# Layer norm on pairs of row tiles, and blockwise quantization in interleaved jobs

### What does this kernel compute?

```python
xn = _layernorm(x, axis=-1)                       # 1024 columns
s = _L0_attn_ref(xn, gain, w_q, w_k, w_v, w_o)    # scores over the head dim
g = _silu(_L0_ffn_ref(xn, w_gate, w_up, w_down))
x = x + s * g
xn = _layernorm(x, axis=-1)
s = _L1_attn_ref(xn, Wq, bq, Wk, bk, Wv, bv, Wo, bo)
g = _silu(_L1_ffn_ref(xn, weight))
x = x + s * g
...
def fp4_quant_dequant(x):                         # on xn, on h and on the weights
    xb = x.reshape(..., -1, 16)
    scale = maximum(max(abs(xb), axis=-1, keepdims=True) / 6.0, 1e-12)
    xn = xb / scale
    idx = searchsorted(_MID, abs(xn))
    q = _GRID[idx] * sign(xn) * scale
def _L0_ffn_ref(x, w_gate, w_up, w_down):         # fp4_linear quantizes both operands
    h = silu(fp4_linear(x, w_gate)) * fp4_linear(x, w_up)   # 2816 columns
    return fp4_linear(h, w_down)
```

### What does the change do?

The quantization is rewritten as `fp4_quant_multi`, which takes a list of jobs and issues each of its 20 steps for all jobs before the next step; `fp4_quant` calls it with one job. `emit_p1b_up` gives it the two halves of a tile as two jobs, each with its own temporaries. `emit_p0` and `emit_p2a` load, normalize and store two tiles at once, as 128 x 2048, every second iteration, and the projections follow four tiles behind instead of two. The norm's new form `ln_tile2` squares on VectorE instead of ScalarE, and subtracts and scales in two operations with broadcast operands instead of one with two scalars per partition. In `emit_p0` the pair is quantized as one 128 x 2048 job with one set of temporaries.

```diff
@@ -376,30 +376,36 @@
 
 
 
+def fp4_quant_multi(P, jobs, tag="q"):
+    def each(fn):
+        for i, (ob, x, t) in enumerate(jobs):
+            fn(i, ob, x, t)
+    each(lambda i, ob, x, t: red(P, t["bm"], x, ALU.max, absval=True,
+         src_fn=lambda ap: ap.rearrange("p (g b) -> p g b", b=16), tag=f"{tag}.bm{i}"))
+    each(lambda i, ob, x, t: ts(P, t["bm"], t["bm"], 1.0 / 6.0, 1e-12,
+         ALU.mult, ALU.max, tag=f"{tag}.s{i}"))
+    each(lambda i, ob, x, t: recip(P, t["rs"], t["bm"], tag=f"{tag}.rs{i}"))
+    each(lambda i, ob, x, t: gbm(P, t["w"], x, t["rs"], 16, tag=f"{tag}.w{i}"))
+    each(lambda i, ob, x, t: act(P, t["A"], t["w"], AF.Abs, scale=2.0, tag=f"{tag}.a2{i}"))
+    each(lambda i, ob, x, t: ts(P, t["A"], t["A"], MAGIC, -MAGIC, ALU.add, ALU.add, tag=f"{tag}.r1{i}"))
+    each(lambda i, ob, x, t: ts(P, t["A"], t["A"], 0.5, 2.0, ALU.mult, ALU.min, tag=f"{tag}.t1{i}"))
+    each(lambda i, ob, x, t: act(P, t["B"], t["w"], AF.Abs, tag=f"{tag}.a1{i}"))
+    each(lambda i, ob, x, t: ts(P, t["B"], t["B"], MAGIC, -MAGIC, ALU.add, ALU.add, tag=f"{tag}.r2{i}"))
+    each(lambda i, ob, x, t: ts(P, t["B"], t["B"], -2.0, 0.0, ALU.add, ALU.max, tag=f"{tag}.t2{i}"))
+    each(lambda i, ob, x, t: ts(P, t["B"], t["B"], 2.0, None, ALU.min, tag=f"{tag}.t2b{i}"))
+    each(lambda i, ob, x, t: act(P, t["C"], t["w"], AF.Abs, scale=0.5, tag=f"{tag}.a5{i}"))
+    each(lambda i, ob, x, t: ts(P, t["C"], t["C"], MAGIC, -MAGIC, ALU.add, ALU.add, tag=f"{tag}.r3{i}"))
+    each(lambda i, ob, x, t: ts(P, t["C"], t["C"], -2.0, 0.0, ALU.add, ALU.max, tag=f"{tag}.t4{i}"))
+    each(lambda i, ob, x, t: ts(P, t["C"], t["C"], 2.0, None, ALU.mult, tag=f"{tag}.t4b{i}"))
+    each(lambda i, ob, x, t: act(P, t["D"], t["w"], AF.Sign, tag=f"{tag}.sg{i}"))
+    each(lambda i, ob, x, t: tt(P, t["A"], t["A"], t["B"], ALU.add, eng="gpsimd", tag=f"{tag}.u1{i}"))
+    each(lambda i, ob, x, t: tt(P, t["A"], t["A"], t["C"], ALU.add, eng="gpsimd", tag=f"{tag}.u2{i}"))
+    each(lambda i, ob, x, t: tt(P, t["A"], t["A"], t["D"], ALU.mult, eng="gpsimd", tag=f"{tag}.sx{i}"))
+    each(lambda i, ob, x, t: gbm(P, ob, t["A"], t["bm"], 16, tag=f"{tag}.o{i}"))
+
+
 def fp4_quant(P, out_bf, x, tmp, tag="q"):
...
+    fp4_quant_multi(P, [(out_bf, x, tmp)], tag=tag)
 
 
 
@@ -609,6 +615,24 @@
             copy(P, dv, wt[b], eng="vector", tag=f"{tag}.cp{c}")
 
 
+def ln_tile2(P, x2, sqbuf, f, tag):
+    m2 = f.take(2)
+    ss = f.take(2)
+    var = f.take(2)
+    g3 = lambda ap: ap.rearrange("p (g b) -> p g b", b=D)
+    red(P, m2, x2, ALU.add, src_fn=g3, tag=tag + ".mu")
+    tt(P, sqbuf, x2, x2, ALU.mult, tag=tag + ".sq")
+    red(P, ss, sqbuf, ALU.add, src_fn=g3, tag=tag + ".ss")
+    ts(P, m2, m2, 1.0 / D, None, ALU.mult, tag=tag + ".m")
+    tt(P, var, m2, m2, ALU.mult, tag=tag + ".m2")
+    ts(P, ss, ss, 1.0 / D, 1e-5, ALU.mult, ALU.add, tag=tag + ".v")
+    tt(P, ss, ss, var, ALU.subtract, tag=tag + ".ve")
+    act(P, var, ss, AF.Sqrt, tag=tag + ".sd")
+    recip(P, var, var, tag=tag + ".rs")
+    gbm(P, x2, x2, m2, D, op=ALU.subtract, tag=tag + ".apm")
+    gbm(P, x2, x2, var, D, op=ALU.mult, tag=tag + ".apr")
+
+
 def ln_tile(P, xn, xt, f, tag):
     mean = f.take(1)
     ssum = f.take(1)
@@ -642,35 +666,44 @@
 def emit_p0(ctx, wqT, wkT):
     P, io, sc, sb, pb = ctx["P"], ctx["io"], ctx["sc"], ctx["sb"], ctx["pb"]
     f = Alloc(sb["fpool"])
-    xt = [f.take(D) for _ in range(2)]
-    xnd = [f.take(D) for _ in range(2)]
-    qtmpd = [dict(w=f.take(D), A=f.take(D), B=f.take(D), C=f.take(D), D=f.take(D),
-                  bm=f.take(D // 16), rs=f.take(D // 16)) for _ in range(2)]
+    xt2 = [f.take(2 * D) for _ in range(2)]
+    qtmp2 = dict(w=f.take(2 * D), A=f.take(2 * D), B=f.take(2 * D),
+                 C=f.take(2 * D), D=f.take(2 * D),
+                 bm=f.take(2 * D // 16), rs=f.take(2 * D // 16))
     qfd = [f.take(D) for _ in range(2)]
     smalls = Alloc(sb["fpool"])
     smalls.off = f.off
-    mpn_off = f.off + D + 8
+    mpn_off = f.off + 64
     bb = Alloc(sb["bpool"])
-    xnb = bb.take(D)
-    xqb = bb.take(D)
+    xnb2 = bb.take(2 * D)
+    xqb2 = bb.take(2 * D)
     xnT = [bb.take(D) for _ in range(2)]
     qhd = [bb.take(D) for _ in range(2)]
     khd = [bb.take(D) for _ in range(2)]
 
-    lag = 2
+    lag = 4
     for i in range(NT + lag):
-        if i < NT:
-            b = i % 2
-            x_i = xt[b]
-            xn = xnd[b]
-            dma(P, "sync", x_i, sc_x_tile(io["x_in"], i), tag=f"p0.x{i}")
+        if i < NT and i % 2 == 0:
+            i2 = i // 2
+            b = i2 % 2
+            x2 = xt2[b]
+            dma(P, "sync", x2, io["x_in"][256 * i2:256 * (i2 + 1), 0:D],
+                tag=f"p0.x{i2}",
+                src_fn=lambda ap: ap.rearrange("(a p) c -> p a c", p=128))
             fs = Alloc(sb["fpool"]); fs.off = smalls.off
-            ln_tile(P, xn, x_i, fs, tag=f"p0.ln{i}")
-            dma(P, "gpsimd", sc_x_tile(sc["xn_tm"], i), xn, tag=f"p0.sxn{i}")
-            copy(P, xnb, xn, eng="scalar", tag=f"p0.cb{i}")
-            dma(P, "gpsimd", sc_x_tile(sc["xn_bf"], i), xnb, tag=f"p0.sxb{i}")
-            fp4_quant(P, xqb, xn, qtmpd[b], tag=f"p0.q{i}")
-            dma(P, "gpsimd", sc_x_tile(sc["xq"], i), xqb, tag=f"p0.sxq{i}")
+            ln_tile2(P, x2, qtmp2["A"], fs, tag=f"p0.ln{i2}")
+            dma(P, "gpsimd", sc["xn_tm"][256 * i2:256 * (i2 + 1), 0:D], x2,
+                tag=f"p0.sxn{i2}",
+                dst_fn=lambda ap: ap.rearrange("(a p) c -> p a c", p=128))
+            copy(P, xnb2, x2, eng="scalar", tag=f"p0.cb{i2}")
+            dma(P, "gpsimd", sc["xn_bf"][256 * i2:256 * (i2 + 1), 0:D], xnb2,
+                tag=f"p0.sxb{i2}",
+                dst_fn=lambda ap: ap.rearrange("(a p) c -> p a c", p=128))
+            fp4_quant(P, xqb2, x2, qtmp2, tag=f"p0.q{i2}")
+            dma(P, "gpsimd", sc["xq"][256 * i2:256 * (i2 + 1), 0:D], xqb2,
+                tag=f"p0.sxq{i2}",
+                dst_fn=lambda ap: ap.rearrange("(a p) c -> p a c", p=128))
+        j = i - lag
         j = i - lag
         if j < 0:
             continue
@@ -856,7 +889,6 @@
         bj = j % 2
         xT = xqT[bj]
         ht = h[bj]
-        qtmp = qtmpd[bj]
         hqb = hqd[bj]
         for ec in range(EC):
             dmat(P, "sync", xT.sub(0, 128, 128 * ec, 128 * (ec + 1)),
@@ -873,12 +905,13 @@
                    start=(ec == 0), stop=(ec == EC - 1), tag=f"p1u.mm{j}.{si}.{ec}")
             tt(P, ht.sub(0, 128, i0, i0 + nw), ht.sub(0, 128, i0, i0 + nw),
                pv, ALU.mult, tag=f"p1u.h{j}.{si}")
+        jobs = []
         for hf in range(2):
-            t = dict(qtmp)
+            t = dict(qtmpd[hf])
             t["w"] = ht.sub(0, 128, HB * hf, HB * (hf + 1))
-            fp4_quant(P, hqb.sub(0, 128, HB * hf, HB * (hf + 1)),
-                      ht.sub(0, 128, HB * hf, HB * (hf + 1)), t,
-                      tag=f"p1u.q{j}.{hf}")
+            jobs.append((hqb.sub(0, 128, HB * hf, HB * (hf + 1)),
+                         ht.sub(0, 128, HB * hf, HB * (hf + 1)), t))
+        fp4_quant_multi(P, jobs, tag=f"p1u.q{j}")
         dma(P, "gpsimd", sc_x_tile(sc["hq"], j), hqb, tag=f"p1u.st{j}")
 
 
@@ -918,22 +951,28 @@
 def emit_p2a(ctx, WqTs, WkTs):
     P, sc, sb, pb = ctx["P"], ctx["sc"], ctx["sb"], ctx["pb"]
     f = Alloc(sb["fpool"])
-    x1t = [f.take(D) for _ in range(2)]
-    xn1d = [f.take(D) for _ in range(2)]
+    x1t2 = [f.take(2 * D) for _ in range(2)]
+    sqb = f.take(2 * D)
     smalls = f.off
     bb = Alloc(sb["bpool"])
-    xnbd = [bb.take(D) for _ in range(2)]
+    xnb2 = bb.take(2 * D)
     xT = [bb.take(D) for _ in range(2)]
     qkd = [bb.take(D) for _ in range(2)]
-    lag = 2
+    lag = 4
     for i in range(NT + lag):
-        if i < NT:
-            b = i % 2
-            dma(P, "sync", x1t[b], sc_x_tile(sc["x1"], i), tag=f"p2.x{i}")
+        if i < NT and i % 2 == 0:
+            i2 = i // 2
+            b = i2 % 2
+            x2 = x1t2[b]
+            dma(P, "sync", x2, sc["x1"][256 * i2:256 * (i2 + 1), 0:D],
+                tag=f"p2.x{i2}",
+                src_fn=lambda ap: ap.rearrange("(a p) c -> p a c", p=128))
             fs = Alloc(sb["fpool"]); fs.off = smalls
-            ln_tile(P, xn1d[b], x1t[b], fs, tag=f"p2.ln{i}")
-            copy(P, xnbd[b], xn1d[b], eng="scalar", tag=f"p2.cb{i}")
-            dma(P, "gpsimd", sc_x_tile(sc["xn1_bf"], i), xnbd[b], tag=f"p2.sxb{i}")
+            ln_tile2(P, x2, sqb, fs, tag=f"p2.ln{i2}")
+            copy(P, xnb2, x2, eng="scalar", tag=f"p2.cb{i2}")
+            dma(P, "gpsimd", sc["xn1_bf"][256 * i2:256 * (i2 + 1), 0:D], xnb2,
+                tag=f"p2.sxb{i2}",
+                dst_fn=lambda ap: ap.rearrange("(a p) c -> p a c", p=128))
         j = i - lag
         if j < 0:
             continue
```

More of the change, by code:

```diff
@@ L375, in gbm @@
     return P.op(eng, fn, [src, small], [dst], tag)
-def fp4_quant(P, out_bf, x, tmp, tag="q"):
[L380 to L402, removed]
```

### Where does the old version spend its time?

How to read it: one execution, slowest core, us unless ns; L and a number is a source line. 1 busy time by engine, 2 the same in 40 slices (tenths; PEclk the granted TensorE clock), 3 DMA queues, 4 the chain that set the end, 5 groups by cost and what they waited for, 6 DMA issues and landing times.

```text
span 9884.0 us, 79222 instructions; the slowest of 8 cores (9844.2 to 9884.0 us)
## 1 busy us (share of the span) xinstructions
PE 4656.6 (47%) x17838; PEld 1645.1 (17%) x17838; DVE 4000.2 (40%) x5433; ACT 2369.0 (24%) x3591; POOL 1698.7 (17%) x1020
## 2 busy tenths in 40 slices
PE   1322225766232222222455546685656666666666
PEld 0111113422110000000111135330101111011101
DVE  4666436456645555555200135212232224222223
ACT  2333223333211111111000011112333331333332
POOL 2222223234423333333100001110000000000000
PEclk8666657766555555556566669785555556555555
DMA  4111143343231111111322234431000004000003
GB/s 110 58 54 54 34 117 97 98 141 125 79 89 40 40 40 41 44 42 41 77 76 80 76 116 111 107 96 31 11 12 14 9 9 131 9 14 12 9 14 121
DMA packets 681803, 612.15 MB, mean 62 GB/s; under 512 B 579068, under 2 KB 579708, under 8 KB 672134
## 3 DMA queue, kind: packets, MB, share of 16 engines
q1 hardware_dynamic: 623174, 369.29, 14.8%
q0 software_dynamic: 58176, 237.80, 6.7%
HBM read 269.87 MB, written 237.76 MB: 51 GB/s over the span
## 4 chain that ended last, share of the span: by engine, by line
DVE 28%; PE 27%; issue 12%; SPq 10%; ACT 8%; POOL 7%; DMA 6%; DVEq 1%; ACTq 0%; POOLq 0%
PE pb L352 27%; DVE fpool L290 10%; SPq L276 9%; POOL fpool L301 7%; ACT fpool L317 5%; DVE fpool L331 5%; DVE fpool L341 3%; DVE fpool L301 2%; DVE fpool L373 2%; ACT apool L317 2%; DVE fpool L289 1%; DVE bpool L373 1%; DVE fpool L346 1%; DMA qf<-bpool 1%; DVE apool L301 1%
## 5 line engine op out<-in xcount | busy, mean ns | idle before, releaser
L352 PE MATMUL pb<-wpool,bpool 128*128 128x512 bf16 (+1 forms) x7040 | 2123.9, 460 | 2573.0 <-DVE fpool L301 1451.6
L317 ACT ACTIVATE fpool<-fpool 128x1024 f32<-128x1024 f32 (+4 forms) x1073 | 1154.9, 1120 | 3725.1 <-DVE fpool L373 2275.2
L301 POOL TENSOR_TENSOR fpool<-fpool 128x1408 f32<-128x1408 f32 (+1 forms) x468 | 1352.6, 2890 | 2126.5 <-DVE fpool L289 2091.1
L352 PEld LDWEIGHTS pb<-wpool,bpool 128*128 128x128 bf16 x7040 | 784.5, 113 | 3884.9 <-issue 3652.4
L290 DVE TENSOR_SCALAR fpool<-fpool 128x1408 f32<-128x1408 f32 (+5 forms) x1316 | 1246.8, 958 | 340.7 <-ACT fpool L317 253.3
L352 PE MATMUL pb<-apool 128*65 128x512 bf16 (+7 forms) x2560 | 1091.3, 558 | 359.1 <-DVE apool L301 284.0
L317 ACT ACTIVATE apool<-pb 128x512 bf16<-128x512 f32 (+3 forms) x1280 | 669.8, 533 | 651.9 <-PE pb L352 642.1
L341 DVE COPY fpool<-pb 1x512 f32<-1x512 f32 (+1 forms) x512 | 341.3, 680 | 954.3 <-PE pb L352 953.3
L352 PE MATMUL pb<-bpool,wpool 128*128 128x128 bf16 x6144 | 478.8, 243 | 524.7 <-ACT bpool L338 179.2
L352 PE MATMUL pb<-fpool,ones_col 64*1 64x512 f32 x512 | 476.5, 1031 | 504.9 <-DVE fpool L301 322.9
L373 DVE TENSOR_TENSOR bpool<-fpool 128x1024 bf16<-128x1024 f32 (+1 forms) x220 | 301.5, 1371 | 971.2 <-POOL fpool L301 931.3
(11 more groups left out here) (67 smaller groups left out, 2140.7 us busy)
## 6 DMA issues: line engine op xcount, KB each, us to landing
gate_s<-fpool POOLq DMA_DIRECT2D x32, 1408.0 KB, 6.1
fpool<-gate_s SPq DMA_DIRECT2D x32, 1408.0 KB, 6.0
fpool<-x_in SPq DMA_DIRECT2D x64, 512.0 KB, 4.0
fpool<-x SPq DMA_DIRECT2D x64, 512.0 KB, 4.8
hq<-bpool POOLq DMA_DIRECT2D x32, 704.0 KB, 3.4
xn_tm<-fpool POOLq DMA_DIRECT2D x32, 512.0 KB, 5.1
xn_bf<-bpool POOLq DMA_DIRECT2D x64, 256.0 KB, 3.0
bpool<-xn_bf SPq DMA_TRANSPOSE x1024, 2.3
```

The source lines that it names most:

```text
L301: return e.tensor_tensor(dap, aap, bap, _op)
L317: return e.activation(_d.ap, _s.ap, _f, **kw)
L352: return e.matmul(_o.ap, _l.ap, _r.ap, start=_st, stop=_sp)
```

### What were the times without the change?

| What | Value |
|---|---|
| Time, median of 2 runs | 9902.38 us (9893.12 to 9911.64) |
| The profiled execution's own time | 9885.83 us |
| Its span on the slowest core | 9884.0 us (all cores: 9844.2 to 9884.0) |
| TensorE matmul busy | 4656.6 us (47%), 17838 instructions |
| VectorE busy | 4000.2 us (40%), 5433 instructions |
| ScalarE busy | 2369.0 us (24%), 3591 instructions |
| GpSimd busy | 1698.7 us (17%), 1020 instructions |
| Chain that ended last | VectorE 28%, TensorE 27%, issue 12%, SyncE's DMA queue 10%, ScalarE 8%, GpSimd 7% |

### Did it help?

New time over old: 1.0054, so slower.

The changed kernel takes 9940.96 us (median of 14 runs, 9931.78 to 9990.93) against 9892.33 us for the kernel before (13 runs). The ratio is 1.0054, with a 95% interval from 1.0039 to 1.0070: it is slower by about half a per cent, some 50 us.

The account below looks back on a forecast made before the run. The prediction took three stages to be paced by in-order VectorE work: 9902 + 165 (first stage) - 155 (up-projection) + 150 (layer 1 query and key) = 10062 us. It predicted 10060 us, 8 times in 10 between 9950 and 10150.

Parts of the forecast that it names:

- +165 us in the first stage: First stage, layer 0: longer norms and bare head norms less quantization savings, +10 us a pair over 16 pairs.
- -155 us in the up-projection: Up-projection: interleaving the two halves takes 5 us off a tile, over 32 tiles.
- +150 us in the layer 1 query and key stage: Layer 1 query and key: the pair's norm between evictions costs about +9.5 us a pair.
- I take 5 us off a tile: Up-projection: most of the first ScalarE wait and one output pass hidden, GpSimd passes still queue; -155 us over 32.
- one output pass as hidden behind GpSimd: Up-projection: interleaving hides one VectorE output pass of 1.62 us.
- VectorE's fast passes held while GpSimd's first sums run: Up-projection: VectorE's fast passes stay held during GpSimd's first sums, which limits the gain to 5 us a tile.
- the strongest way to a faster kernel: Up-projection: VectorE not held during the interleaved GpSimd sums, another 6 us a tile, 190 us: about 9870 us.
- longer norms: First stage: the paired norm takes about 13.4 us, against 2 x 3.7 to 4 before.
- the head norms of every second tile: First stage: scores, query matmuls, eviction and square no longer run under the next tile's quantization, bare at about 9 us.
- a little for the doubled quantization: First stage: quantizing a pair as one job saves only launches and latencies, perhaps 4 us a pair.
- the longer norm of a pair: Layer 1 query and key: norm between evictions grows from 3.7 to 13.4 us every second tile; TensorE fills only four banks.
- the other tile of the pair: Layer 1 query and key: the tile without a norm gains almost nothing, since its evictions go at TensorE's pace.

### Why the prediction missed its range

The measured outcome is a sum of two opposite effects, and the main cause of its being slower is the pairing. With the interleaved up-projection alone the kernel took 9668.07 us, 2.1% less than before; the two paired stages cost 2.7% on top of that, which leaves the changed kernel at 9940.96 us, 0.5% slower.

**Direction and structure: right.** The forecast was +165 us in the first stage, -155 us in the up-projection and +150 us in the layer 1 query and key stage, 10060 us in all and, 8 times in 10, at least 9950 us. The stages measured +152, -223 and +122 us. Of the 121 us between forecast and result, 68 lie in the up-projection, 28 in the layer 1 stage and 13 in the first stage; the kernel before itself measured 9892 us, 10 us below the 9902 us that the forecast started from.

**The failed step: "I take 5 us off a tile" of the up-projection.** It measured 7.0 us (6.6 to 7.1 over the eight cores), because the gaps between passes that depend on each other had no term. Of its three reasons one held: interleaving hides most of VectorE's wait for ScalarE, which was 1.63 us in each half before and is 0.63 us for both now. Two were wrong. It counted one output pass as hidden behind GpSimd, but that pass grew from 1.62 to 4.42 us, since it is held until GpSimd's last pass ends. It had VectorE's fast passes held while GpSimd's first sums run; in the changed kernel it is the other way about, and the first sum is held for 8.47 us. With the order changed so that VectorE is held again, the time stayed the same (ratio 1.0061 against 1.0054), so this was worth nothing either way; and the 6 us a tile that the prediction offered, if VectorE were not held, as the strongest way to a faster kernel did not come.

What paid beside the hidden wait were the closed gaps: from the reductions to the end of the first scaling a half took 4.62 us before, both take 7.63 us now, and a fast pass takes 0.82 us in a row instead of 0.92 us. Most of the gain lies in the front part of the quantization: with the back part, from VectorE's last three fast passes on, done one half after the other as before, some 154 of the 223 us stayed. How they divide among wait and gaps is read from the timeline and was not tried by itself.

**First stage, +165 us forecast, +152 us measured: right, with its reasons.** The forecast added longer norms and the head norms of every second tile, which stand with nothing beside them, and took off a little for the doubled quantization. Both costs were taken back by experiments, one at a time. With the norm's old form the stage gave back 77 us; with the next tile's matmuls issued ahead of the scores it gave back 140 us. By the timeline, both together exceed 152 us because the doubled quantization saves: 34.2 us a pair against some 38 us before, about 60 us over 16 pairs.

**Layer 1 query and key, +150 us forecast, +122 us measured: the sum nearly right, one reason missing.** The prediction put the loss down to the longer norm of a pair, during which TensorE can fill only four of its output banks, and to the other tile of the pair, which gains nothing because its evictions (the passes that copy matmul results out of the banks) then go at TensorE's pace. Both are in the trace: TensorE stands idle for 10.87 us at such a norm, and VectorE's wait for matmuls grew from 33 to 79 us. What the prediction had no term for is that this pace itself fell: the granted clock of the stage, as a share of full speed, went from 0.93 before to 0.81. So the form of the norm, by the prediction's own figures worth about 90 us (13.4 us a pair against some 7.7), did not come back in time: with the old form, on the same pairs, VectorE was busy for 86 us less, but the clock stayed at 0.79, VectorE's wait for matmuls rose to 92 us, and the stage gave back only 37 us (46 us on the mean of four cores). Spreading the norm over two iterations, on top of the old form, gave back another 69 us (57 us on that mean), with the clock at 0.89 and the wait at 48 us. The clock was not varied by itself, so how much of the 69 us it makes, and how much the gap alone, stays open.

### What carries over to other kernels?

Larger tiles in an in-order stage save launches, but they also bunch up the work that used to cover another engine's latency: look at what stands bare in the iteration that has lost its cover. Issuing the next tile's matmuls ahead of the last dependent step brought back 140 us here without a smaller tile. Interleaving two independent chains paid here through closed gaps and hidden waits; for VectorE's and GpSimd's passes like these, count the sum, not the longer of the two. And look at how long a shorter pass still leaves TensorE idle: the old norm took 86 us of VectorE's work out of the layer 1 stage, the clock stayed low, and the stage fell by only 37 us.

### What did the runs show of the hardware?

VectorE's fast passes and output passes of the quantization and GpSimd's sums exclude each other for the whole of a pass. GpSimd's first sum took 8.47 us behind six fast VectorE passes in a row; a VectorE output pass took 4.42 us behind GpSimd and 1.62 us alone; and six fast passes, six sums and two output passes took 26.5 us, where 26.6 us is their sum by estimate. The Trainium skill's page "SBUF — State Buffer", section "SBUF: two separate sides", describes it as an exclusive lock on a shared pair of ports, taken by whoever starts first for the whole instruction. The trace agrees as far as one pass goes, with the 4.42 us. Which engine comes next depends on the neighbours: when consecutive VectorE passes are independent of each other, GpSimd gets in only after the last of them (8.47 us); when each depends on the one before, GpSimd gets in between (8.21 us for two sums, and VectorE's two passes take 4.64 us).

TensorE's granted clock fell after a long wait. In the changed kernel, after 10.69 us without a matmul, the next stretch of the layer 1 stage ran at 0.50 of full speed, 1.2 GHz (the first line below; length, busy times, PEclk, DMA share and GB/s). In the kernel before, where the idle time ahead was 1.49 us, such a stretch ran at 1.00, 2.4 GHz (the second). It is no single case: on core 4 the first 2.5 us behind each of the changed kernel's 13 waits of 10.3 to 11.5 us ran at 0.50, and behind 24 of the 28 waits of 1.5 to 2.5 us in the kernel before they ran at 1.00. Waits of 2.7 to 4.3 us were followed by either level in the kernel before, so the length of one wait alone does not settle it.

```profile
6030.10:6035.00 4.90, 4.41 (x42) 4.44 (x43) 2.52 (x9) 1.91 (x1) 0.71 (x1) 0.50 0.41 162
```

```profile
6016.40:6020.50 4.10, 3.89 (x64) 3.60 (x64) 2.06 (x7) 1.81 (x3) 1.18 (x2) 1.00 0.27 88
```
